# Rotary tables spread on TensorE, the q/k weights loaded in two halves, and new instruction orders

**Profile.** One profiled execution on the slowest core, in us unless ns is written; L12 is line 12 of the kernel. 1 busy time (PEld: TensorE's weight loads), 2 busy tenths in 40 slices (PEclk: granted clock), 3 DMA queues, 4 the chain that ended last, 5 costly groups with the idle time before them and its releaser, 6 DMA issues.

```text
span 346.3 us, 6133 instructions; the slowest of 8 cores (337.0 to 346.3 us)
## 1 busy us (share of the span) xinstructions
PE 315.2 (91%) x2329; PEld 178.0 (51%) x2329; DVE 244.4 (71%) x311; ACT 171.6 (50%) x199; POOL 111.3 (32%) x186
## 2 busy tenths in 40 slices
...
GB/s 177 277 90 176 234 199 143 61 158 86 4 1 120 126 6 49 178 185 71 219 175 22 28 167 128 28 46 181 24 3 33 3 61 38 4 77 95 20 0 121
DMA packets 19852, 33.02 MB, mean 95 GB/s; under 512 B 3824, under 2 KB 9520, under 8 KB 19824
## 3 DMA queue, kind: packets, MB, share of 16 engines
...
q10 hardware_dynamic: 512, 0.79, 1.3%
...
## 4 chain that ended last, share of the span: by engine, by line
PE 57%; DMA 14%; DVE 10%; SPq 6%; issue 5%; ACT 4%; POOL 3%; ACTq 1%; POOLq 0%; DVEq 0%
PE psum L719 16%; PE psum L697 9%; PE psum L667 9%; PE psum L571 7%; DVE pmax L929 6%; DMA sc<-rsum_dram 5%; PE psum L624 4%; PE psum L674 3%; ACT pt L813 3%; PE psum L582 3%; DMA qs<-parts_dram 2%; DMA wqk<-wqk_in_dram 2%; PE psum L610 2%; DMA qs<-mrow 2%; SPq L453 1%
## 5 line engine op out<-in xcount | busy, mean ns | idle before, releaser
L929 DVE TENSOR_REDUCE pmax<-psum 128x2 f32<-128x1024 f32 (+3 forms) x160 | 171.6, 1112 | 39.5 <-PE psum L674 24.5
L813 ACT ACTIVATE pt<-psum 128x1024 f32<-128x1024 f32 x144 | 143.1, 1031 | 87.5 <-PE psum L697 86.6
L719 PE MATMUL psum<-pt,v_aug 128*17 128x512 f32 (+3 forms) x768 | 82.0, 517 | 3.4 <-POOL pt L1071 2.4
L697 PE MATMUL psum<-qs,ks 50*128 50x512 f32 (+3 forms) x384 | 68.6, 403 | 7.6 <-DMA qs<-mrow 5.1
L667 PE MATMUL psum<-ks,qs 48*128 48x512 f32 (+3 forms) x384 | 73.0, 405 | 2.5 <-DMA qs<-parts_dram 1.2
L1071 POOL TENSOR_SCALAR_AFFINE_SELECT pt<-pt 128x256 f32<-128x256 f32 (+1 forms) x48 | 23.1, 482 | 129.6 <-ACT pt L813 129.5
L697 PEld LDWEIGHTS psum<-qs,ks 50*128 50x128 f32 x384 | 34.9, 197 | 48.2 <-issue 15.2
L667 PEld LDWEIGHTS psum<-ks,qs 48*128 48x128 f32 x384 | 35.8, 193 | 35.9 <-ACT pt L813 11.1
L571 PE MATMUL psum<-xnT,wqk 128*128 128x512 f32 x64 | 34.6, 682 | 5.5 <-DVE pmax L929 4.0
L674 PEld LDWEIGHTS psum<-maskr,identr 64*128 64x128 f32 x384 | 35.7, 196 | 2.2
L674 PE MATMUL psum<-maskr,identr 64*128 64x128 f32 (+1 forms) x384 | 36.6, 269 | 0.0
...
## 6 DMA issues: line engine op xcount, KB each, us to landing
...
```

What stands on the lines that cost most here:

```text
L697: last = nc.tensor.matmul(bank[:, a, at:at + HALF - f], fr(ks[g][rows, n, jj * P:(jj + 1) * P]), fr(qs[g][rows, n, t0 + f:t0 + HALF]), sta ...
L719: last = nc.tensor.matmul(values_of(q, half)[32 * h:32 * h + VC, f:HALF], v_aug[b][:, jj, g * QH + h, :], src[:, a, at:at + HALF - f], sta ...
L813: nc.scalar.activation(pt_of(q, r)[:], bank_of("E", q, r), ACT.Exp, scale=SCORE_SCALE).then_inc(signal["act", "E"], 1)
L929: nc.vector.tensor_reduce(pmax[:, :, pairs[0]:pairs[-1] + 1, i, c], src, AX, ALU.max).then_inc(signal["dve", "MAX"], 1)
```

**Old kernel.**

| | before |
|---|---|
| median of 3 runs | 349.58 us (348.96 to 353.95) |
| the profiled execution: time | 349.44 us |
| its span on the slowest core (core 3) | 346.3 us |
| spans of all eight cores | 337.0 to 346.3 us |
| TensorE matmul busy | 315.2 us (91%) |
| VectorE / ScalarE / GpSimd busy | 244.4 / 171.6 / 111.3 us |
| granted TensorE clock, mean of core 3 | 0.926 |
| moved by DMA | 33.02 MB, mean 95 GB/s |
| first row maximum (MAX) starts | 45.09 us |

**Reference program.**

```python
xn = _layernorm(x, axis=-1)                      # (x - m) / sqrt(v + 1e-5)
x = x + attention(xn, ...) + ffn(xn, ...)

# attention: T = 1024, H = 16 heads, Dh = 16
qkv = x @ w_qkv.T + b_qkv
freqs = pos[:, None] * inv_freq[None, :]         # 8 frequencies, the same for every head
re = xe * cos - xo * sin
ro = xe * sin + xo * cos
scores = jnp.einsum('bhtd,bhsd->bhts', q, k) / jnp.sqrt(jnp.float32(Dh))
probs = jax.nn.softmax(jnp.where(causal, scores, -jnp.inf), axis=-1)
out = jnp.einsum('bhts,bhsd->bhtd', probs, v) ... @ w_out.T + b_out

# ffn
result = x @ base_w.T + base_b
gating = softmax(x @ router_w.T + router_b).astype(bfloat16)
lora_out = jnp.einsum('bsr,erd,bse->bsd', x @ lora_A, lora_B, gating)
return result + lora_out * 2.0
```

**Patch.**

- cos and sin no longer come as two 128 x 1024 tables (512 KB each). One 16 x 1024 tensor (64 KB: 8 rows of cos, 8 of sin) is loaded; four new steps, CS, multiply 512 columns of it by a 0/1 selection matrix on TensorE into a PSUM bank, and ScalarE copies each bank into cos or sin. GpSimd fills the selection matrix.
- The q/k weights (512 KB) are loaded by two transfers of half the heads each; each projection of the first sequence waits for its own half.
- variance + eps is now one VectorE instruction behind the statistics; before, GpSimd did that and minus the mean, each in an instruction of its own, ahead of the power -0.5. GpSimd's own normalisation subtracts the mean.
- All five lists of ORDER and the bank list are new. In the head, V steps come ahead of and between the first QK steps, the transfer of the q/k weights stands behind wv and three of the four loads of x, and the second sequence's x is asked for earlier. Halfway, two maxima and one exponential more stand ahead of the first O step.

```diff
 ORDER = {
     "pe": steps("""
-    T.0.1 T.0.0 QK.0.0-1 T.0.3 T.0.2 QK.0.4 QK.0.2-3 V.0.3 V.0.2 V.0.0-1 QK.0.5 QK.0.7 VB.0.0 QK.0.6 GT.0.0 F.0.2-3 MAX.0.0-2 F.0.1 F.0.0 MAX.0.3-5
+    CS.0.1 CS.0.0 CS.0.2-3 T.0.0-1 V.0.0 QK.0.0 V.0.1 T.0.3 QK.0.1 T.0.2 V.0.3 VB.0.0 V.0.2 QK.0.2-3 QK.0.7 QK.0.4 QK.0.6 GT.0.0 QK.0.5 F.0.1 F.0.3
+    F.0.0 F.0.2 MAX.0.0-1 T.1.1 T.1.0 MAX.0.2-5 QK.1.1 T.1.3 QK.1.0 MT.0.0 V.1.0 MAX.0.6-7 T.1.2 MAX.0.8-11 QK.1.2 QK.1.5 MAX.0.12 E.0.0 MAX.0.13
...
-    E.4.12 MAX.5.19 O.0.0 O.0.3 MT.0.6 E.4.13 MAX.6.0-1 E.4.14 MAX.6.2 O.0.2 MAX.6.3 E.4.15 MAX.6.4 PV.4.6 E.4.16 MAX.6.5 E.4.17 PV.4.7 MAX.6.6 E.5.0
+    E.4.9 MAX.5.16 PV.4.4 E.4.10 MAX.5.17-19 E.4.11 PV.4.5 E.4.12 MAX.6.0-1 E.4.13 MT.0.6 O.0.1 E.4.14 MAX.6.2 O.0.3 O.0.0 MAX.6.3 E.4.15 MAX.6.4
...
     "act": steps("""
-    T.0.1 T.0.0 T.0.2-3 hi.0.0 V.0.3 hi.0.1 V.0.2 V.0.0-1 GE.0.0 K0.0.0 GT.0.0 K0.0.1 T.1.1 T.1.0 hi.0.2-3 T.1.2-3 V.1.0 hi.1.0 E.0.0-3 V.1.2 E.0.4
+    CS.0.0 T.0.0-1 CS.0.3 CS.0.1 V.0.0-1 T.0.3 T.0.2 hi.0.0 V.0.3 V.0.2 CS.0.2 GE.0.0 GT.0.0 hi.0.1 K0.0.0 hi.0.2 T.1.1 T.1.0 K0.0.1 hi.0.3 T.1.3 V.1.0
...
     "sp": steps("""
-    X.0.1 X.0.0 X.0.2-3 WQ.0.0 TB.0.1-2 TB.0.0 CW.0.6 ON.0.0 WV.0.0 ID.0.0 ON.0.1 CW.0.1 X.1.0 CW.0.0 CW.0.2 X.1.3 Wh.0.0 ON.0.3 Wl.0.0 CW.0.5 CW.0.3-4
+    X.0.0 TB.0.1 X.0.1 CW.0.3 WV.0.0 X.0.3 TB.0.0 WQ.0.0 X.0.2 X.1.0 CW.0.0 X.1.1 CW.0.6 X.1.3 WQ.0.1 CW.0.4 CW.0.1-2 CW.0.5 Wh.0.0 Wl.0.0 ID.0.0 X.1.2
...
             def tables(n):
-                dst, src = ((bqk, bqk_in), (cos, cos_in), (sin, sin_in))[n]
-                sp.dma_start(dst[:], src).then_inc(tables_landed, 16)
+                if n == 0:
+                    sp.dma_start(bqk[:], bqk_in).then_inc(bqk_landed, 16)
+                else:
+                    sp.dma_start(angles, angles_in).then_inc(angles_landed, 16)
...
                 elif kind == "WQ":
-                    sp.dma_start(wqk[:], wqk_in).then_inc(wqk_landed, 16)
+                    sp.dma_start(wqk[:, :, 2 * idx:2 * idx + 2, :], wqk_in[:, :, 2 * idx:2 * idx + 2, :]).then_inc(wqk_landed[idx], 16)
...
-                if TURN["pe", ("QK", b, n)] == 1:
-                    pe.wait_ge(wqk_landed, 16)
+                if b == 0:
+                    pe.wait_ge(wqk_landed[g], 16)
...
+            def expand_angles(n):
+                bank = free_banks("CS", 0, n)
+                half, table = divmod(n, 2)
+                if TURN["pe", ("CS", 0, n)] == 1:
+                    pe.wait_ge(angles_landed, 16)
+                nc.tensor.matmul(bank, sel_angles[:, table, :], angles[:, half * HALF:(half + 1) * HALF], start=True, stop=True).then_inc(signal["pe", "CS"], 1)
...
+                elif kind == "CS":
+                    drain((cos, sin)[idx % 2][:, idx // 2 * HALF:(idx // 2 + 1) * HALF], bank_of("CS", 0, idx), kind, b, idx)
...
-                last.then_inc(signal["dve", "S"], 1)
+                last.then_inc(aggr_steps, 1)
+                dve.wait_ge(aggr_steps, TURN["dve", ("S", b, c)])
+                blocks = slice(2 * c, 2 * c + 2)
+                nc.vector.tensor_scalar(veps[:, blocks], mv[:, blocks, 1], EPS, None, ALU.add).then_inc(signal["dve", "S"], 1)
...
                 dve.wait_ge(*done("pe", "QK", b, n))
-                dve.wait_ge(tables_landed, 16 * 3)
+                for table in range(2):
+                    dve.wait_ge(*made("CS", 0, 2 * half + table))
+                dve.wait_ge(bqk_landed, 16)
...
                 pool.wait_ge(*made("S", b, c))
-                nc.gpsimd.tensor_scalar(minus_mean[:, blocks], mv[:, blocks, 0], -1.0, None, ALU.mult)
-                nc.gpsimd.tensor_scalar(veps[:, blocks], mv[:, blocks, 1], EPS, None, ALU.add).then_inc(rstd_steps, 1)
-                pool.wait_ge(rstd_steps, TURN["pool", ("R", b, c)])
                 nc.gpsimd.tensor_tensor(rstd[:, blocks], veps[:, blocks], minus_half[:, blocks], ALU.pow).then_inc(signal["pool", "R"], 1)
```

More of the change, by code:

```diff
@@ L87 @@
[L87 to L94, removed]
@@ L95 @@
-    E.3.16 MAX.5.2 PV.3.7 MAX.5.3 E.3.17 MAX.5.4 PV.3.8 E.4.0 MAX.5.5 PV.3.9 E.4.1 MAX.5.6 E.4.2 MAX.5.7 E.4.3 MAX.5.8 E.4.4 MAX.5.9 PV.4.0 E.4.5
-    MAX.5.10 E.4.6 PV.4.1 MAX.5.11 E.4.7 MAX.5.12 PV.4.2 E.4.8 MAX.5.13-14 E.4.9 PV.4.3 MAX.5.15 E.4.10 MAX.5.16 PV.4.4 E.4.11 MAX.5.17 PV.4.5 MAX.5.18
-    E.4.12 MAX.5.19 O.0.0 O.0.3 MT.0.6 E.4.13 MAX.6.0-1 E.4.14 MAX.6.2 O.0.2 MAX.6.3 E.4.15 MAX.6.4 PV.4.6 E.4.16 MAX.6.5 E.4.17 PV.4.7 MAX.6.6 E.5.0
-    MAX.6.7 O.0.1 E.5.1 MAX.6.8 E.5.2 PV.4.8 E.5.3 MAX.6.9 PV.4.9 E.5.4 MAX.6.10-11 E.5.5 PV.5.0 MAX.6.12 E.5.6 MAX.6.13 PV.5.1 E.5.7 MAX.6.14 PV.5.2
@@ L99 @@
[L99 to L102, removed]
@@ L103 @@
-    E.7.11-12 PV.7.5 E.7.13 SS.1.0 E.7.14-15 PV.7.6 E.7.16-17 PV.7.7 SV.1.0 PV.7.8-9 O.1.2 SS.1.1 O.1.0 SV.1.1 O.1.1 LP.1.0
+    CS.0.1 CS.0.0 CS.0.2-3 T.0.0-1 V.0.0 QK.0.0 V.0.1 T.0.3 QK.0.1 T.0.2 V.0.3 VB.0.0 V.0.2 QK.0.2-3 QK.0.7 QK.0.4 QK.0.6 GT.0.0 QK.0.5 F.0.1 F.0.3
+    F.0.0 F.0.2 MAX.0.0-1 T.1.1 T.1.0 MAX.0.2-5 QK.1.1 T.1.3 QK.1.0 MT.0.0 V.1.0 MAX.0.6-7 T.1.2 MAX.0.8-11 QK.1.2 QK.1.5 MAX.0.12 E.0.0 MAX.0.13
+    QK.1.4 MAX.0.14 QK.1.3 QK.1.6-7 V.1.2 MAX.0.15-16 E.0.1 MAX.0.17 V.1.3 MAX.0.18 E.0.2 MAX.0.19 V.1.1 MT.0.1 E.0.3 MAX.1.0 E.0.4 MAX.1.1 PV.0.0
@@ new lines @@
+    MAX.1.2 PV.0.1 MAX.1.3 PV.0.2 MAX.1.4 GT.1.0 MAX.1.5 F.1.3 MAX.1.6 E.0.5 MAX.1.7 F.1.2 E.0.6 MAX.1.8-9 E.0.7 MAX.1.10 F.1.0 MAX.1.11 E.0.8 MAX.1.12
+    F.1.1 MAX.1.13 E.0.9 MAX.1.14 PV.0.3 MAX.1.15 E.0.10 MAX.1.16 PV.0.4 E.0.11 MAX.1.17 PV.0.5 E.0.12 MAX.1.18-19 E.0.13 PV.0.6 MAX.2.0 E.0.14 MT.0.2
+    MAX.2.1 E.0.15 MAX.2.2 PV.0.7 MAX.2.3 E.0.16 MAX.2.4 E.0.17 MAX.2.5-6 E.1.0 PV.0.8 MAX.2.7 E.1.1 PV.0.9 MAX.2.8 E.1.2 MAX.2.9 E.1.3 MAX.2.10-11
+    E.1.4 PV.1.0 MAX.2.12 E.1.5 MAX.2.13-14 E.1.6 PV.1.1 E.1.7 MAX.2.15 E.1.8 PV.1.2 MAX.2.16 E.1.9 PV.1.3 MAX.2.17 E.1.10 MAX.2.18 PV.1.4 MAX.2.19
@@ new lines @@
+    E.1.11 PV.1.5 MAX.3.0 E.1.12 MAX.3.1-2 E.1.13 PV.1.6 E.1.14 MT.0.3 MAX.3.3 E.1.15 MAX.3.4 E.1.16 MAX.3.5 PV.1.7 MAX.3.6 E.1.17 MAX.3.7 PV.1.8 E.2.0
+    MAX.3.8 E.2.1 MAX.3.9 E.2.2 PV.1.9 MAX.3.10 E.2.3 MAX.3.11 PV.2.0 MAX.3.12 E.2.4 MAX.3.13 PV.2.1 E.2.5 MAX.3.14 E.2.6 MAX.3.15 E.2.7 MAX.3.16
+    PV.2.2 E.2.8 MAX.3.17 E.2.9 MAX.3.18 PV.2.3 E.2.10 MAX.3.19 E.2.11 PV.2.4 MAX.4.0 MT.0.4 E.2.12 MAX.4.1 E.2.13 PV.2.5 E.2.14 MAX.4.2 E.2.15 PV.2.6
+    MAX.4.3 E.2.16 MAX.4.4 PV.2.7 E.2.17 MAX.4.5 E.3.0 PV.2.8 MAX.4.6 E.3.1 MAX.4.7 PV.2.9 E.3.2 MAX.4.8 E.3.3 MAX.4.9 E.3.4 MAX.4.10-11 E.3.5 PV.3.0
@@ new lines @@
+    E.3.6 MAX.4.12 PV.3.1 MAX.4.13 E.3.7 MAX.4.14 PV.3.2 E.3.8 MAX.4.15 E.3.9 MAX.4.16 E.3.10 PV.3.3 MAX.4.17 E.3.11 MAX.4.18 PV.3.4 E.3.12 MAX.4.19
+    E.3.13 PV.3.5 MAX.5.0 E.3.14 MT.0.5 MAX.5.1 E.3.15 MAX.5.2 PV.3.6 MAX.5.3 E.3.16 MAX.5.4 PV.3.7 E.3.17 MAX.5.5 PV.3.8 E.4.0 MAX.5.6 PV.3.9 E.4.1
+    MAX.5.7 E.4.2 MAX.5.8 E.4.3 MAX.5.9 E.4.4 MAX.5.10 PV.4.0 E.4.5 MAX.5.11 E.4.6 PV.4.1 MAX.5.12 E.4.7 MAX.5.13 PV.4.2 MAX.5.14 E.4.8 MAX.5.15 PV.4.3
+    E.4.9 MAX.5.16 PV.4.4 E.4.10 MAX.5.17-19 E.4.11 PV.4.5 E.4.12 MAX.6.0-1 E.4.13 MT.0.6 O.0.1 E.4.14 MAX.6.2 O.0.3 O.0.0 MAX.6.3 E.4.15 MAX.6.4
@@ new lines @@
+    PV.4.6 MAX.6.5 E.4.16 MAX.6.6 O.0.2 E.4.17 MAX.6.7 E.5.0 PV.4.7 MAX.6.8 E.5.1 MAX.6.9 PV.4.8 E.5.2 MAX.6.10 PV.4.9 E.5.3 MAX.6.11 E.5.4 PV.5.0
+    MAX.6.12 E.5.5 MAX.6.13 PV.5.1 E.5.6 MAX.6.14 E.5.7 MAX.6.15 PV.5.2 MAX.6.16 E.5.8 MAX.6.17 PV.5.3 E.5.9 MAX.6.18-19 E.5.10 PV.5.4 E.5.11 MAX.7.0
+    MT.0.7 E.5.12 MAX.7.1 E.5.13 PV.5.5 E.5.14 MAX.7.2 E.5.15 PV.5.6 E.5.16 MAX.7.3-4 E.5.17 MAX.7.5 PV.5.7 MAX.7.6 E.6.0 PV.5.8 MAX.7.7 E.6.1 PV.5.9
+    MAX.7.8 E.6.2 MAX.7.9 E.6.3 MAX.7.10-11 E.6.4 PV.6.0 E.6.5 MAX.7.12 PV.6.1 MAX.7.13 E.6.6 PV.6.2 MAX.7.14 E.6.7 MAX.7.15 E.6.8 MAX.7.16 E.6.9
@@ L104 @@
+    MAX.7.17 PV.6.3 E.6.10 MAX.7.18-19 E.6.11 PV.6.4 E.6.12-13 MT.0.8 E.6.14 PV.6.5 E.6.15 PV.6.6 E.6.16-17 PV.6.7 E.7.0-1 PV.6.8-9 E.7.2-3 PV.7.0
+    E.7.4-6 PV.7.1 E.7.7 PV.7.2 E.7.8-10 PV.7.3-4 E.7.11-14 PV.7.5 E.7.15 PV.7.6 E.7.16 SS.1.0 E.7.17 PV.7.7 SV.1.0 PV.7.8-9 O.1.2 SS.1.1 O.1.0 SV.1.1
+    O.1.1 LP.1.0
     """),
     "act": steps("""
-    T.0.1 T.0.0 T.0.2-3 hi.0.0 V.0.3 hi.0.1 V.0.2 V.0.0-1 GE.0.0 K0.0.0 GT.0.0 K0.0.1 T.1.1 T.1.0 hi.0.2-3 T.1.2-3 V.1.0 hi.1.0 E.0.0-3 V.1.2 E.0.4
@@ L110 @@
+    T.1.2 hi.1.0 E.0.0 V.1.2 E.0.1 V.1.3 E.0.2 hi.1.1 V.1.1 E.0.3 GE.1.0 E.0.4 EV.0.0 GT.1.0 E.0.5-6 hi.1.3 E.0.7-17 E.1.0-1 EV.0.1 E.1.2-12 EV.1.0
+    E.1.13-16 hi.1.2 E.1.17 E.2.0-2 EV.1.1 E.2.3-7 EV.2.0 E.2.8-17 E.3.0-1 EV.2.1 E.3.2-7 EV.3.0 E.3.8-17 E.4.0 EV.3.1 E.4.1-7 EV.4.0 E.4.8-17 E.5.0-4
+    EV.4.1 E.5.5-8 EV.5.0 E.5.9-17 E.6.0-1 EV.5.1 E.6.2-6 EV.6.0 E.6.7-17 E.7.0-1 EV.6.1 E.7.2-14 EV.7.0 E.7.15-17 EV.7.1 SV.1.0-1
     """),
     "dve": steps("""
-    S.0.1 S.0.0 N.0.1 N.0.0 S.0.3 S.0.2 N.0.3 N.0.2 QK.0.0-1 sum.0.0 QK.0.2-3 lo.0.0 sum.0.1 QK.0.4 lo.0.1 GL.0.0 GA.0.0 VB.0.0 QK.0.6 S.1.3 QK.0.7
@@ L113 @@
[L113 to L116, removed]
@@ L117 @@
```

(17 more changed lines are left out.)

57 lines of the change are left out of this document (29 added, 28 removed).

**Forecast.** It took TensorE as nearly full from the first MAX step on, leaving only the head and single later stalls to gain from; 2.5 + 1 + 0.5 + 1 = 5 us gave 344.6 us, range 340.5 to 349 us.

**Effect.** Faster: a run takes 4.3% less time than it did.

The kernel after the change took 333.25 us (median of 4 runs, 333.1 to 335.06); the kernel before, on the same chip, took 349.27 us (347.81 to 353.95). The ratio is 0.9566, with a 95% interval of 0.9515 to 0.9618: 16 us, or 4.3%, faster. The forecast was 344.6 us with a range down to 340.5.

What follows compares the result with a forecast made beforehand.

Steps and rivals of the forecast that it cites:

- 1 us from the late waits: Later quads: late row maxima (5.21 us) and first O step's wait for scaled sums (7.08 us transfer); 1 us gained.
- 1 us for a better clock: Head: CS and V steps ahead of the projection matmuls fill TensorE's idle time at reduced clock (0.68); 1 us gained.
- 2.5 us less before the first maximum, as 960 KB of loads go: Head, to 45.09 us: fewer table loads and second sequence's x moved earlier, out of the full DMA stretch; 2.5 us gained.
- less what the four CS products cost: Head: a deduction from the 1 us for a better clock, for the four CS products; no size was given.
- TensorE was busy 13.03 of 15 us there and becomes the next limit: Head, the stretch with DMA engines busy 0.93: TensorE limits next, so the gain is 2.5 us, not 7.
- 0.5 us for the inverse deviation: VectorE's 1.9 us wait over four steps: two GpSimd instructions leave that path, one VectorE instruction joins; 0.5 us gained.
- The way to the other side: Head and new orders: second rotated unit delayed, TensorE limits, another row-maxima wait like 5.21 us; 352 us, no separate chance.

Runs made afterwards that it cites:

- the run with filler: Kernel before, nothing moved, with unread products of a zero tile on TensorE just ahead of five waits: 340.55 us against 348.76 us, ratio 0.9767.

**Why the prediction was wrong.**

The direction was right and the size was not: 333.25 us against a forecast of 344.6, below the range.

**The main cause of the measured gain is the new orders, above all the late ones, which take waits of TensorE away and with them most of the stretches at half clock that followed.** With only the lists from about 175 us on changed, and none of the new parts, the kernel took 340.09 us against 348.76 us (ratio 0.9692, interval 0.9621 to 0.9763). The whole change gave 0.9566. What the late orders gave is shown by that run; how much of it is waiting time and how much is clock is estimated below.

- *"1 us from the late waits."* This is the step that failed most. I saw the row maxima that came late and the first O step that waited for the scaled sums, and gave both together 1 us. The stretch from the row maxima of quad 4 to those of quad 7 became 7.1 us shorter (mean of eight cores) and the tail behind them 4.1 us. I priced neither TensorE's idle time in full (3.2 and 1.9 us on the slowest core, with 2.4 us more near 324 us) nor the half clock that came after it. Moving one scaling step on GpSimd behind two masks, and nothing else, took the kernel from 348.76 to 345.07 us (ratio 0.9906, interval 0.9865 to 0.9947); I had not looked at the tail at all.
- *"1 us for a better clock."* This was a term for the head only, and far too small for the kernel. The granted clock of the profiled core was 0.926 before, with falls in seven places, and I took that as given. Span times (1 − clock), means of the eight cores, is 341.7 × 0.052 = 17.8 us before and 326.4 × 0.011 = 3.6 us after: 14 us, nearly the 15.3 us that the span lost. With products of a zero tile put into TensorE's idle time ahead of five waits, and nothing moved, the kernel before took 340.55 us and not 348.76 (ratio 0.9767, interval 0.9659 to 0.9875); there this measure fell by 10 us and the mean span by 7.7. So most of such a loss is real time, though not all of it. The waits come on top: all that the profile lists for TensorE sum to 26.5 us before and 17.9 us after (means of eight cores), 8.6 us less. The clock and the waits are thus parts of like size; how they share the 15.3 us exactly is not shown. The fall is to about half the pace: the same eight products took 1.05 us in one stretch of the kernel before and 1.91 us in another, in a window with a mean clock of 0.72. The Trainium skill has in "TensorE: Matmul & The Clock Gate", "Part 1: The HAM clock gate", that the throttled state is the default and activity releases it; the run with filler agrees, as its mean clock rose from 0.948 to 0.976.
- *"2.5 us less before the first maximum, as 960 KB of loads go."* For the head as a whole the sign was wrong. The loads did go, and the DMA engines did empty (busy 0.54 of the time between 30 and 45 us, and not 0.93), but the first maximum started at 50.2 us on average and not at 45.0. The four products that build the tables (CS) stand ahead of the first transposes and took 3.8 to 3.9 us on four cores and 7.2 us on four. I had set them off in a half sentence, "less what the four CS products cost", and the sum of the forecast gave them nothing. With the whole change but the tables loaded in full and no products, the first maximum started at 44.5 us. With all the new parts and the old orders the kernel took 349.88 us against 348.76; with the new orders and the tables loaded in full it took 325.24 to 326.65 us in the three of eleven executions in which no core's mean clock fell to 0.91 (337.74 to 339.53 us in the others), against 333.25 for the whole change. So building the tables on TensorE in place of loading them, the part that I argued for most, costs about 7 us of the time where the clock holds, and 4.3 us of the mean span (326.4 against 322.1). The lighter loads without the products were not run, so what they give by themselves stays open.
- *"TensorE was busy 13.03 of 15 us there and becomes the next limit."* This holds in the kernel after, where it was busy 15.00 of the same 15 us on the slowest core, and more so than I used it: if TensorE is the next limit in the head, then products added to it are on the path.
- *"0.5 us for the inverse deviation."* VectorE's wait for it fell from 1.9 to 0.3 us over four steps, but VectorE then waited 5.6 us for the transposes. The move was hidden; neither it nor the split of the q/k weights was run alone.
- *The way to the other side: V delays the rotation, TensorE becomes the limit in the head, and a new wait for row maxima opens.* That wait did not open: TensorE waited at most 0.7 us for the transfer of row maxima on any core, and had waited up to 2.2 to 4.6 us. A wait for VectorE to join row maxima is 1.9 us long at 86 to 96 us (1.25 us at 117 to 124 us before), too little to turn the outcome. A part of that rival did come: TensorE, with the four products, became the limit in the head.

What the early orders give follows only as a difference. The row maxima of quad 4 were joined at 204.9 us in the kernel before, at 200.8 with the whole change, and at 196.4 with the whole change but the tables loaded in full (means of eight cores), 8.5 us ahead of the kernel before; the q/k weights in two halves and VectorE's addition are in that too. Which of the early moves does it, V ahead of QK or the earlier loads of the second sequence's x, was not tried and stays open.
